# Blocks of four tiles in place of two in a fused recommender kernel

## The edit

The blocks hold 2, 4, 4, 4 and 2 tiles. A matmul of layers 1 and 2 has up to 512 moving columns in place of 256, layer 3 up to 256 in place of 128. The four dots chunks of a block go to one column group each, unsummed over chunks. A matmul per tile, with the dots as its weights and a 128x4 0/1 matrix as the moving side, sums the chunks and makes rows at once; another one per pair of tiles adds the last dot from h3. ScalarE alone keeps h3. The first load of W1 is split over two queues, with W2 and the item ids issued by ScalarE. The three layer 1 banks rotate, in place of four.

```diff
-    S = 2
-    N = S * P
-    BLOCKS = TILES // S
...
+    Q = 32
+    BANK = 512
...
+    SIZE = [2] + [4] * ((TILES - 4) // 4) + [2]
+    BLOCKS = len(SIZE)
+    FIRST = [sum(SIZE[:b]) for b in range(BLOCKS)]
+    LAST = BLOCKS - 1
+    def rows_of(b):
+        return SIZE[b] * P
+    def pieces(b, table):
+        per_table = SIZE[b] // 2
+        before = sum(SIZE[:b]) + table * per_table
+        return list(range(before, before + per_table))
...
         tp = [psum("tp0"), psum("tp1")]
-        h1p = [[psum(f"h1p{buf}{n}") for n in range(C2)] for buf in range(2)]
-        h23_bank, dot_bank = psum("h23_bank"), psum("dot_bank")
-        h2p, h3p = h23_bank[:, 0:N], h23_bank[:, N:N + P]
-        last_part = h23_bank[:, N + P:N + P + S]
-        dotp, dotTp = dot_bank[:, 0:P], dot_bank[:, P:2 * P]
-        def dot_regions(b):
-            return (tp[0][:, 0:P], tp[0][:, P:2 * P]) if b == BLOCKS - 1 else (dotp, dotTp)
+        h1p = [psum("h1p0"), psum("h1p1"), psum("h1p2")]
+        h2p, dotp, mixed = psum("h2p"), psum("dotp"), psum("mixed")
+        h3p = mixed[:, 0:BANK // 2]
+        foldp = mixed[:, BANK - 1:BANK]
+        last_part = tp[1][:, 0:2]
+        def rowsp(b):
+            return tp[0][:, 0:4 * SIZE[b]] if b == LAST else mixed[:, BANK // 2:BANK // 2 + 4 * SIZE[b]]
+        def of_piece(tile, k):
+            return tile[:, k * BANK:(k + 1) * BANK]
+        def chunk(tile, b, c):
+            start = FIRST[b] * C1 * P + c * rows_of(b)
+            return tile[:, start:start + rows_of(b)]
...
-            sp.dma_start(ids[:, 1, :], item_ids.rearrange("(p t) -> p t", t=TILES)).then_inc(ids_landed[1], 16)
-            sp.dma_start(w1[:, :, :], dW1.rearrange("(c p) n -> p c n", p=P)).then_inc(w1_landed, 16)
+            sp.dma_start(w1[:, 0:CH, :], dW1[0:HALF, :].rearrange("(c p) n -> p c n", p=P)).then_inc(w1_landed[0], 16)
...
-            for k in range(UNITS):
-                if k < 2:
-                    pool.wait_ge(ids_ready, k + 1)
-                for s in range(S):
-                    t = (k // 2) * S + s
-                    pool.indirect_dma_start(
-                        out=x[:, k, s, :], out_offset=None, in_=TABLES[k % 2],
-                        in_offset=bass.IndirectOffsetOnAxis(ap=row_ids[:, k % 2, t:t + 1], axis=0),
-                    ).then_inc(x_landed[k], 16)
+            for b in range(BLOCKS):
+                for table in range(2):
+                    if b == 0:
+                        pool.wait_ge(ids_ready, table + 1)
+                    for t in range(FIRST[b], FIRST[b] + SIZE[b]):
+                        pool.indirect_dma_start(
+                            out=x[:, table, t, :], out_offset=None, in_=TABLES[table],
...
+            act.dma_start(ids[:, 1, :], item_ids.rearrange("(p t) -> p t", t=TILES)).then_inc(ids_landed[1], 16)
+            act.dma_start(w1[:, CH:C1, :], dW1[HALF:D, :].rearrange("(c p) n -> p c n", p=P)).then_inc(w1_landed[1], 16)
+            act.dma_start(w2[:, :, :], dW2.rearrange("(c p) n -> p c n", p=P)).then_inc(w2_landed, 16)
...
+            def keep_dots(b):
+                act.wait_ge(dots_done, b + 1)
+                if b >= 2:
+                    act.wait_ge(rows_done, b - 1)
+                nc.scalar.activation(dots[:, b % 2, 0:rows_of(b)], dotp[:, 0:rows_of(b)], ACT.Copy).then_inc(dots_ready, 1)
...
+            def keep_h3(b):
                 act.wait_ge(h3_done, b + 1)
-                if b == 0:
-                    act.wait_ge(zeroed, 4)
-                if b >= 2:
-                    act.wait_ge(dots_done, b - 1)
...
+            for table in range(2):
+                act.wait_ge(w1_landed[table], 16)
+                nc.scalar.activation(w1_hi[:, table * CH:(table + 1) * CH, :], w1[:, table * CH:(table + 1) * CH, :],
+                                     ACT.Copy).then_inc(w1_hi_ready, 1)
             act.wait_ge(w2_landed, 16)
             nc.scalar.activation(w2_hi[:, :, :], w2[:, :, :], ACT.Copy).then_inc(w2_hi_ready, 1)
-            whole_of(0)
+            act.wait_ge(vec_ready, 1)
+            hi_of(0, 0)
+            whole_of(0, 0)
             for b in range(BLOCKS):
-                if b >= 2:
-                    keep_dots(b - 2)
-                hi_of(2 * b + 1)
+                hi_of(b, 1)
+                whole_of(b, 1)
                 if b >= 1:
+                    keep_dots(b - 1)
                     keep_h2(b - 1)
-                whole_of(2 * b + 1)
-                if b + 1 < BLOCKS:
-                    hi_of(2 * b + 2)
+                if b < LAST:
+                    hi_of(b + 1, 0)
+                    whole_of(b + 1, 0)
                 if b >= 1:
-                    keep_h3_first(b - 1)
-                if b + 1 < BLOCKS:
-                    whole_of(2 * b + 2)
-            keep_dots(BLOCKS - 2)
-            keep_dots(BLOCKS - 1)
-            keep_h2(BLOCKS - 1)
-            keep_h3_first(BLOCKS - 1)
+                    keep_h3(b - 1)
+            keep_dots(LAST)
...
+            def keep_rows(b):
+                dve.wait_ge(rows_done, b + 1)
+                nc.vector.tensor_copy(rows[:, FIRST[b]:FIRST[b] + SIZE[b], :],
+                                      rowsp(b).rearrange("p (t i) -> p t i", i=4)).then_inc(rows_kept, 1)
...
             for b in range(BLOCKS):
                 if b >= 2:
-                    keep_parts(b - 2)
-                if b >= 1:
-                    lo_of(2 * b + 1)
-                if b >= 1:
-                    keep_h3_second(b - 1)
-                if b + 1 < BLOCKS:
-                    lo_of(2 * b + 2)
-                keep_h1(b)
-            keep_parts(BLOCKS - 2)
-            keep_parts(BLOCKS - 1)
-            dve.wait_ge(parts_ready, BLOCKS)
-            of_tile = parts[:, :, :, :, :].rearrange("p b s h i -> p (b s) h i")
-            nc.vector.tensor_tensor(both[:, :, :], of_tile[:, :, 0, :], of_tile[:, :, 1, :], ALU.add).then_inc(both_ready, 1)
-            dve.wait_ge(both_ready, 1)
-            nc.vector.scalar_tensor_tensor(cross2[:, :], both[:, :, 1], 1.0, both[:, :, 2], ALU.add, ALU.mult).then_inc(cross2_ready, 1)
-            keep_h3_second(BLOCKS - 1)
+                    keep_rows(b - 2)
+                lo_of_table(b, 1)
+                keep_h1_hi(b, 0)
+                keep_h1_lo(b, 0)
+                keep_h1_hi(b, 1)
+                if b < LAST:
+                    lo_of_table(b + 1, 0)
+                keep_h1_lo(b, 1)
+            keep_rows(LAST - 1)
+            keep_rows(LAST)
...
-            def transpose_unit(k):
-                pe.wait_ge(x_landed[k], 16 * S)
-                if k >= 2:
-                    pe.wait_ge(whole_ready, k - 1)
-                for s in range(S):
-                    for c in range(CH):
-                        last = nc.tensor.transpose(tp[k % 2][:, c * N + s * P:c * N + (s + 1) * P],
-                                                   x[:, k, s, c * P:(c + 1) * P], ident[:, :])
-                last.then_inc(xT_done, 1)
+            def transpose_table(b, table):
+                N = rows_of(b)
+                for k in pieces(b, table):
+                    if k >= 2:
+                        pe.wait_ge(whole_ready, k - 1)
+                    chunks = range(CH) if SIZE[b] == 2 else [k - pieces(b, table)[0]]
+                    for s in range(SIZE[b]):
+                        if k == pieces(b, table)[0]:
+                            pe.wait_ge(x_landed[table][FIRST[b] + s], 16)
+                        for place, c in enumerate(chunks):
+                            last = nc.tensor.transpose(tp[k % 2][:, place * N + s * P:place * N + (s + 1) * P],
+                                                       x[:, table, FIRST[b] + s, c * P:(c + 1) * P], ident[:, :])
+                    last.then_inc(xT_done, 1)
 
             def layer1_half(b, table):
-                k = 2 * b + table
-                pe.wait_ge(hi_ready, k + 1)
+                hi_of_chunk = [pieces(b, table)[0 if SIZE[b] == 2 else c] + 1 for c in range(CH)]
+                if b == 0:
+                    pe.wait_ge(w1_lo_ready, table + 1)
                 for n in range(C2):
-                    if table == 0 and n == C2 - 1 and b == 0:
-                        transpose_unit(1)
-                    if table == 0 and b >= 2:
-                        pe.wait_ge(h1_lo_ready, C2 * (b - 2) + n + 1)
+                    g = C2 * b + n
+                    if table == 0 and g >= 3:
+                        pe.wait_ge(h1_lo_ready, g - 2)
                     cols = slice(n * P, (n + 1) * P)
-                    out = h1p[b % 2][n][:, 0:N]
+                    out = h1p[g % 3][:, 0:rows_of(b)]
                     for c in range(CH):
                         wc = table * CH + c
-                        mm(out, w1_hi[:, wc, cols], xT_hi[:, k, c, :], start=(wc == 0), stop=False)
-                        mm(out, w1_lo[:, wc, cols], xT_hi[:, k, c, :], start=False, stop=False)
-                    pe.wait_ge(lo_ready, k + 1)
```

(223 more changed lines are left out.)

78 lines of the change are left out of this document (21 added, 57 removed).

## What the kernel has to compute

```python
x0 = jnp.concatenate([user_emb[user], item_emb[item]], axis=-1)   # 2048 x 512, two gathers of 256
x1 = x0 * (x0 @ cw1)[:, None] + x0
x2 = x0 * (x1 @ cw2)[:, None] + x1
h = jax.nn.relu(x0 @ dW1 + db1)      # 512 -> 256
h = jax.nn.relu(h @ dW2 + db2)       # 256 -> 128
h = jax.nn.relu(h @ dW3 + db3)       # 128 -> 64
out = jnp.concatenate([x2, h], axis=-1) @ Wo + bo
return out.reshape(-1)
```

## The kernel as it stood

| what | value |
|---|---|
| device time, median of 3 (lowest to highest) | 69.8 us (69.74 to 69.94) |
| span of the profiled execution | 98.3 us |
| TensorE matmul busy | 66.3 us, 541 instructions |
| TensorE weight loads busy | 55.8 us |
| VectorE, ScalarE, GpSimd busy | 34.7, 29.2, 32.1 us |
| mean granted TensorE clock | 0.826 of full |
| gathers, share of the 16 DMA engines' span | 40.9% |

### One profiled run, no edit

One profiled execution on the slowest core, in us unless ns is written; L12 is line 12 of the kernel. 1 busy time (PEld: TensorE's weight loads), 2 busy tenths in 40 slices (PEclk: granted clock), 3 DMA queues, 4 the chain that ended last, 5 costly groups with the idle time before them and its releaser, 6 DMA issues.

```text
span 98.3 us, 1403 instructions
## 1 busy us (share of the span) xinstructions
PE 66.3 (68%) x541; PEld 55.8 (57%) x541; DVE 34.7 (35%) x87; ACT 29.2 (30%) x59; POOL 32.1 (33%) x38
## 2 busy tenths in 40 slices
PE   3990896406800400002699999999999999999961
PEld 3990795306600300002459878978879788887741
DVE  4324032002002100003047439368375493664751
ACT  5040324004000000000082176273561844627140
POOL 2578777777777777770000000000000000000000
PEclk9999579965597555555555999999999999999999
DMA  0676889799998989898880000000000000000000
GB/s 6 191 144 90 102 83 107 82 90 95 92 83 87 95 93 98 83 98 92 97 88 7 0 0 0 7 0 0 0 10 0 0 0 0 3 7 0 0 0 3
DMA packets 3098, 5.00 MB, mean 51 GB/s; under 512 B 1285, under 2 KB 2068, under 8 KB 3092
## 3 DMA queue, kind: packets, MB, share of 16 engines
q0 software_dynamic: 1536, 4.20, 40.9%
q1 hardware_dynamic: 1556, 0.72, 2.8%
HBM read 4.91 MB, written 0.01 MB: 50 GB/s over the span
## 4 chain that ended last, share of the span: by engine, by line
PE 56%; issue 27%; DMA 7%; POOL 6%; ACT 1%; DVE 1%
PE h1p L385 11%; PE tp L369 8%; PE h1p L386 8%; PE h1p L390 8%; POOL x L174 6%; DMA x<-L_rec_user_emb,row_ids 6%; PE dot_bank L420 5%; PE h_bank L431 3%; PE h_bank L402 3%; PE dot_bank L440 3%; PE h_bank L405 2%; PE h_bank L403 2%; DMA ids<-r_user 2%; PE dot_bank L445 1%; PE h_bank L489 1%
## 5 line engine op out<-in xcount | busy, mean ns | idle before, releaser
L187 ACT ACTIVATE xT_hi<-tp 128x512 fp32r<-128x512 f32 x16 | 9.6, 598 | 47.7 <-remote 30.1
L385 PE MATMUL h1p<-xT_hi,w_hi 128*128 128x256 f32 x64 | 20.1, 333 | 4.6 <-issue 4.6
L386 PE MATMUL h1p<-xT_hi,w_lo 128*128 128x256 f32 x64 | 18.2, 303 | 0.0
L402 PE MATMUL h_bank<-h_hi,w_hi 128*128 128x256 f32 x16 | 5.7, 358 | 18.4 <-issue 18.4
L385 PEld LDWEIGHTS h1p<-xT_hi,w_hi 128*128 128x128 f32 x64 | 13.4, 209 | 7.7 <-issue 7.7
L174 POOL DMA_INDIRECT x<-L_rec_item_emb,row_ids x16 | 16.1, 1004 | 4.9 <-issue 4.9
L174 POOL DMA_INDIRECT x<-L_rec_user_emb,row_ids x16 | 15.3, 956 | 6.3 <-issue 4.6
L266 DVE TENSOR_TENSOR xT_lo<-tp,xT_hi 128x512 fp32r<-128x512 f32 x16 | 11.1, 692 | 17.7 <-issue 8.9
L293 DVE TENSOR_SCALAR h_hi<-h1p,neg_b 128x256 fp32r<-128x256 f32 x16 | 7.6, 477 | 22.2 <-remote 20.9
L402 PEld LDWEIGHTS h_bank<-h_hi,w_hi 128*128 128x128 f32 x16 | 3.2, 201 | 19.4 <-issue 19.4
L369 PE MATMUL tp<-ident,x 128*128 128x128 f32 x64 | 11.4, 307 | 3.7 <-DMA x<-L_rec_user_emb,row_ids 3.7
(11 more groups left out here) (54 smaller groups left out, 50.3 us busy)
## 6 DMA issues: line engine op xcount, KB each, us to landing
w<-L_rec_dW SPq DMA_DIRECT2D x1, 512.0 KB
x<-L_rec_user_emb,row_ids POOLq DMA_INDIRECT x16
x<-L_rec_item_emb,row_ids POOLq DMA_INDIRECT x16, 9.4
w<-L_rec_dW SPq DMA_DIRECT2D x1, 128.0 KB
vec_rows<-L_rec_db SPq DMA_DIRECT2D x2, 0.5 KB
vec_rows<-L_rec_cw SPq DMA_DIRECT2D x2, 2.0 KB
w<-L_rec_dW SPq DMA_DIRECT2D x1, 32.0 KB
ids<-r_user SPq DMA_DIRECT2D x1, 8.0 KB, 1.6
```

The lines of the kernel that those rows point to most:

```text
L187: nc.scalar.activation(xT_hi[:, k, :, :], tp[k % 2][:, :], ACT.Copy).then_inc(hi_ready, 1)
L385: mm(out, w1_hi[:, wc, cols], xT_hi[:, k, c, :], start=(wc == 0), stop=False)
L386: mm(out, w1_lo[:, wc, cols], xT_hi[:, k, c, :], start=False, stop=False)
L402: mm(h2p, w2_hi[:, c, :], h1_hi[:, b % 2, c, :], start=(c == 0), stop=False)
```

## Measured

Change in run time: +2.8%.

The changed kernel takes 71.95 us in the median (71.46 to 73.22) against 69.8; the ratio is 1.028, with a 95% interval of 1.024 to 1.033. It is slower, where faster was forecast, and lies above the range. The profiled execution has a span of 69.4 us at a time of 71.46.

The account below looks back on a forecast made before the run. TensorE was taken to set the pace: 0.3 us saved per four tiles, 1.2 over the sixteen, with 0.9 more at the end and some 0.9 back at the start, gave 68.6 us, from 65.8 to 70.8.

Parts of the forecast that it names:

- The gathers were said to run ahead: Gathers against TensorE: one every 1.25 us, eight in 10.0 us against 12.76 for four tiles, so removing TensorE time moves the end.
- The first block's layer 1 was said to cover the wider second block's user half: At the start: the wider block's user half begins only after four gathers, but layer 1 of the first block covers that.
- TensorE's work was said to fall by 0.3 us per four tiles: Wide matmuls save 0.4 us, fewer stages 0.5, dropped last dots and block transposes 0.9; row matmuls add 1.5.
- The end was said to cost 0.9 us more and the start to give back 0.9: Rows of two blocks between layer 2 and layer 3 add 0.9 us; the reordered start returns some 0.9.
- The strongest way to the other side: Wider second block waits on gathers or two transposed pieces, and dots serialize at 512 columns: together 2 us more; slower 0.25.
- The 18.4 us of waits ahead of layer 2 in the first profile: Long waits in the profiled execution, whose span was 28.5 us above the measured time; taken to be absent without the profiler.
- the weight loads' new queues: Weight loads at new queues: expected to matter little, with no size given.

## Looking back

### Why the prediction was wrong

The forecast was 1.2 us faster; the kernel became 2.15 us slower. The main cause is waiting for gathers: with blocks of four tiles TensorE asks for the early gathers faster than they land. The chain of work that ended last runs through gathers up to 35.19 us, where in the kernel before it leaves them at 15.88.

| | with gather waits | later blocks read rows already there | the waits cost |
|---|---|---|---|
| kernel before | 69.8 us | 68.5 us | 1.2 to 1.5 us |
| changed kernel | 71.95 us | 66.5 us | 5.4 us |

In the second column of times every gather still runs, but later blocks are transposed from the first block's rows and wait for none. There the change wins 2.0 us; the waits then cost it about 4 us more than they cost the kernel before, and the difference is the measured loss.

- **The gathers were said to run ahead, eight in 10.0 us against 12.76 of TensorE's work, so that TensorE time taken away would move the end.** This is the step that failed. 1.25 us is the distance at which GpSimd issues them. They land 1.43 us apart, eight in 11.4 us, and 7.5 us after their issue in the median (3.9 to 9.8); over that time the DMA engines are at least 92% busy in each stretch of 5 us from 10 to 45 us. The Trainium skill, "Perfetto Trace Analysis", in "DMA Instruction — SWDGE (GPSIMD)", says that the profiler's end of such a DMA is the end of descriptor writing and not of the data's movement; this trace agrees, with 0.95 us for the row and 7.5 us to landing. The landing distance alone would still leave the gathers ahead, since four tiles in the settled part take TensorE 12.0 us in the changed kernel. What counts is the early part. With later blocks reading rows already there, TensorE comes from the transposes that need the eighth gather to those that need the twentieth in 14.3 us (15.42 to 29.75), and these twelve gathers take 17.16 us to land; the twentieth landed at 35.19, about 5 us after it would have been wanted, and the waits cost 5.4. The kernel before takes 19.1 us between the same two gathers (19.26 to 38.39), so it never waited after 15.88 us. In the changed kernel little work of earlier blocks falls into that part: the first block, of two tiles, leaves 1.4 us of dots and layer 2 (24.26 to 25.64) where a wide one leaves 2.5 (47.85 to 50.36), and 0.6 us of row matmuls (33.58 to 34.17) where a wide one leaves 1.26.
- **The first block's layer 1 was said to cover the wider second block's user half.** It did not. That half needs four user tiles, and the item tiles of the same block stand behind all of them in the queue. Layer 1 of the first block had ended by 15.2 us, the fourth tile came at 18.03, and the wide layer 1 began at 19.19. The kernel before needed two tiles at that place and went on at 15.88 and from there without a wait on gathers. The wait also let the granted clock fall to 0.76 and 0.89 of full in the stretches 15 to 20 and 20 to 25 us: after TensorE's idling six layer 1 matmuls took 2.34 us at the 1.2 GHz level, where six cost 1.4 at 2.4 GHz. Whether that clock costs anything at the end is open: with idle matmuls in the wait the clock stayed at full, but layer 1 began 2.5 us later, so the one was exchanged for the other, and the kernel took 71.5 us. In the changed kernel TensorE waits for gathers again at 23.57, 29.52 and 35.19 us, so time given back before would at least in part be waited away there.
- **TensorE's work was said to fall by 0.3 us per four tiles.** The direction was right and the size too small: 12.0 against 12.76 us. A wide matmul costs 0.23 in place of twice 0.12, as estimated, and the row matmuls came to 1.26 us for twelve instructions against an estimated 1.5. The gain comes with the width: with the rest of the change and blocks of two throughout, a block takes 7.02 us against 6.38 (0.41 of it a wait for ScalarE) and the kernel 72.19 us.
- **The end was said to cost 0.9 us more and the start to give back 0.9.** From the last layer 1 matmul's successor to the end of the span it is 7.3 us (62.12 to 69.4) against 6.3 (61.40 to 67.7), 1.0 more. Layer 1 of the first block began 1.4 us earlier.
- **The strongest way to the other side** was named rightly as waiting on gathers in the wider second block, with serialized dots beside it, but at 2 us in all and with a chance of one in four. (On top of 68.6 these 2 us give 70.6; the prediction writes 70.8.) The dots didn't get dearer: four tiles take 1.0 us (47.85 to 48.85), where two took 0.58 before (20.49 to 21.07 in a second profile). The waits cost about 4 us more than before, since it is not one wait alone: the three wide halves that follow landed after TensorE asked for them too, up to 35.19 us. With blocks of 2, 2, 2, 4, 4 and 2 the wait at the second block is gone, but wide blocks later still met the gathers, up to 46.3 us, and the kernel took 70.5 us.
- **The 18.4 us of waits ahead of layer 2 in the first profile were left out of the sum**, and rightly: a second profile of the same kernel has a span of 67.7 us without them.

What stays open: the weight loads' new queues, which were expected to matter little, were not tried alone. Layer 1 began at 9.94 us with them and at 11.35 in the second profile of the kernel before. Most of that lies in the landing of the first gathers: the second tile's transposes, which waited for it, began at 8.65 us, and those of the first two tiles at 9.91 before. Whether the queues did that no run shows.

### What to carry to other kernels

Wider blocks save time on the engine that computes and ask for more data before it may begin. Compare the distance at which the engine asks for its inputs with the distance at which they land, not with that at which they are issued, and do it for the early blocks and not only for the settled ones. An engine that asks more slowly than its inputs land soon stops waiting for them, and time saved on it moves the end; one that asks faster gives what it saves to the waits. Where the chain of waits goes over from transfers to compute is the place that tells the two cases apart.

### What the runs showed of the hardware

The 32 gathers of 128 KB leave GpSimd 1.25 us apart and land 1.43 us apart (the eighth to the twentieth), with up to 9.8 us between issue and landing. Matmuls with 128 columns of weights and only 4 moving columns cost about 0.10 us an instruction (eight in 0.82 us, 45.59 to 46.41), not much less than transposes with 128 moving columns (eight in 1.00 us). And one profile of the kernel before had 30 us more in its span than another (98.3 and 67.7 us), with waits on several engines for which the profile names no instruction that they waited for; their cause wasn't found.
